# Graph attention with a residual and a layer norm on 8 cores: at most two loads of adj under way, the residual's rows loaded behind mask 52, the last two tiles masked in halves

## The chip, the cores and the metric

The kernel runs on all 8 cores of one Trainium2 chip. Each core computes 1,024 of the 8,192 destination nodes; the cores exchange nothing. The time is the device time of the slowest core, in microseconds (us). TensorE multiplies, VectorE and ScalarE do elementwise work, GpSimd issues the loads of adj and does a few elementwise operations, SyncE issues the other DMAs.

## The reference

```python
h_prime = (x @ weight.T).reshape(n, heads, f_out)          # x: 8192 x 128 f32, 4 heads x 32
alpha_src = jnp.sum(h_prime * att_src, axis=-1)
alpha_dst = jnp.sum(h_prime * att_dst, axis=-1)
C = alpha_src[None, :, :] + alpha_dst[:, None, :]
adj_t = adj_matrix.T[..., None]                            # adj: 8192 x 8192 f32 of zeros and ones
tau = adj_t * jnp.exp(jnp.maximum(0.2 * C, C))
att_weights = tau / jnp.sum(tau, axis=1, keepdims=True)
z = jnp.einsum('mnh,nhf->mhf', adj_t * att_weights, h_prime)
out = layernorm(x + z.reshape(n, heads * f_out) + bias)    # over the last axis, eps 1e-5
```

## The kernel before

exp(max(0.2 C, C)) is one of two products of a source factor and a destination factor, and the sign of C says which. So for each source tile (128 source nodes on the partitions; there are NT = 64, numbered jt or i from 0) the kernel makes fp8 masks "C > 0 and edge" of 128 x 1024 for each of four heads, and TensorE multiplies them, as weights, with weighted rows of h_prime (`feat`, f16, in a high and a low part). A fifth plane holds "C <= 0 and edge" for the last head, for destination tiles 2 to 7. The 1,024 destinations are DT = 8 destination tiles t, each with its own PSUM bank; all 64 source tiles add up in it.

**Masks.** For tile i ScalarE compares two or three heads (`compare`, L434, how many is in ACT_HEADS and, for the last ten tiles, in LAST_HEADS = 2, 3, 2, 3, ...), VectorE compares the other heads (L517). VectorE then makes the fifth plane (`other_edges`, L541) and ands four planes with the adjacency tile (`keep_edges`, L550), which raises `masks_ready` by one. In VectorE's program the order is other_edges(i-1), compare(i), keep_edges(i-1). Every four tiles both engines also prepare a piece of `feat` (L441, L557, L564). Masks lie in a ring of 8, so both wait on `tile_used` before they write the slot of tile i-8.

**Products.** `products(jt, t)` is one group of 10 matmuls: tile jt against destination tile t. TensorE goes tile by tile through tiles 0 to 59 (8 groups each), waiting for `masks_ready` ahead of each. The last four tiles (LAST_BY_TILE) are multiplied by destination: for t = 0 it takes tiles 60, 61, 62, 63, waiting for each one's mask, then t = 1, and so on. The last product of each t raises `sums_done`.

**Loads.** SyncE loads w, then x transposed in 8 chunks. GpSimd waits for chunk 6 and then issues one load per adjacency tile (L286), 128 x 1024 from f32 to fp8, into a ring of ADJ_RING = 16: the first 16 at once, then one as each tile is used. SyncE waits for 4 masks and loads the core's own rows of x (`xb`, 512 KB, L255) and the bias (64 KB, L256), which are needed at the very end only.

**Closing part.** Pairs of destination tiles are finished by VectorE (`attention_4` for the first, L674 to L694, `attention` for the others, L651 to L694), get xb added (GpSimd L297; the last pair L704), then moments (L710, L714), rstd and shift on GpSimd, normalising on ScalarE (L488; last pair VectorE L720) and a store per pair. GpSimd adds the bias to xb (L291, 2.35 us) once all masks are there.

## Time and profile before

| | |
|---|---|
| time, 3 runs | 249.75 us median (248.78 to 249.98) |
| profiled execution, own time | 248.64 us |
| its span (slowest core, first to last instruction) | 246.9 us (core 3) |
| spans of the 8 cores | 243.9 to 246.9 us |
| busy: TensorE, VectorE, ScalarE | 215.5 (87%), 222.6 (90%), 202.6 (82%) us |

A time is about 1.7 us over its span: work outside the first and last instruction. Engine shares are averages over a start phase (to about 40 us), the loop over tiles (to about 221 us) and the closing part; each part has its own limit. In the rows below, L numbers are lines of the kernel before; PE is TensorE, DVE is VectorE, ACT is ScalarE, POOL is GpSimd; "issue" stands for time in which the engine waited for nothing that the profile shows.

### The profile page before, as it was taken

What the parts mean: (1) busy time and instruction counts of PE and PEld (TensorE: products, weight loads), DVE (VectorE), ACT (ScalarE), POOL (GpSimd) and SP (SyncE); (2) the same over time, 40 slices, a digit from 0 to 9 for tenths busy, and PEclk for the clock granted to TensorE, in tenths of its full rate; (3) what the DMA queues carried; (4) which work ended last, traced back from release to release, by engine and by line L of the source; (5) the groups of instructions that cost most, each with busy time, mean ns of one, the idle gap of its engine ahead of it and who ended that gap; (6) DMA issues with size and microseconds to landing.
All of it is one profiled execution on the core that took longest, in us unless ns stands there. A gap on an engine that the chain in (4) does not pass through costs nothing.

```text
span 246.9 us, 11669 instructions; the slowest of 8 cores (243.9 to 246.9 us)
## 1 busy us (share of the span) xinstructions
PE 215.5 (87%) x5335; PEld 207.8 (84%) x5335; DVE 222.6 (90%) x364; ACT 202.6 (82%) x225; POOL 52.4 (21%) x93
## 2 busy tenths in 40 slices
PE   0799987778999999999999999999999999939900
PEld 0647987777999999999999999999999999929900
DVE  0679999999999999989999999999999999973880
ACT  2067998779999599999999999999999999980030
POOL 1009600200211122212222132222130000003451
PEclk9999999979999999999999999999999999976995
DMA  4996999997576757766676676766661000000011
GB/s 70 287 340 43 69 81 79 92 112 80 47 50 45 52 45 50 60 47 45 48 51 47 48 57 51 48 46 46 54 50 11 7 3 5 3 0 3 3 49 36
DMA packets 13264, 14.56 MB, mean 59 GB/s; under 512 B 1568, under 2 KB 12192, under 8 KB 13216
## 3 DMA queue, kind: packets, MB, share of 16 engines
q0 software_dynamic: 9216, 8.39, 48.1%
q1 hardware_dynamic: 3712, 5.44, 8.2%
q8 instruction: 41, 0.67, 1.1%
q14 instruction: 7, 0.06, 0.1%
q10 hardware_dynamic: 288, 0.00, 0.1%
HBM read 38.47 MB, written 0.52 MB: 158 GB/s over the span
## 4 chain that ended last, share of the span: by engine, by line
ACT 61%; DVE 17%; issue 10%; PE 6%; DMA 3%; POOL 0%; SPq 0%; POOLq 0%; ACTq 0%; DVEq 0%
ACT masks L434 56%; ACT feat L441 5%; DVE masks L517 3%; DMA feat<-in_xT 3%; DVE masks L550 3%; PE ps L349 2%; DVE val L557 2%; DVE x_max L605 2%; PE ps L382 2%; PE ps L361 1%; DVE feat L564 1%; PE ps L392 1%; DVE masks L541 1%; DVE stats L710 1%; DVE hs L694 1%
## 5 line engine op out<-in xcount | busy, mean ns | idle before, releaser
L382 PE MATMUL ps<-feat,masks 128*128 128x66 f16 x3328 | 184.3, 195 | 10.2 <-DVE masks L550 5.0
L434 ACT ACTIVATE masks<-d_rows,s_all 128x1024 fp8e4<-128x1024 f32 x161 | 169.3, 1135 | 0.1
L382 PEld LDWEIGHTS ps<-feat,masks 128*128 128x128 fp8e4 x3328 | 150.7, 99 | 12.1 <-DVE masks L550 6.5
L392 PE MATMUL ps<-feat,adj 128*128 128x99 f16 (+1 forms) x1024 | 135.2, 214 | 0.5 <-issue 0.5
L389 PE MATMUL ps<-feat,masks 128*128 128x66 f16 x768 | 87.2, 194 | 0.0
L550 DVE TENSOR_TENSOR masks<-masks,adj 128x1024 uint32<-128x1024 uint32 x64 | 77.9, 1217 | 3.5 <-ACT masks L434 3.3
L286 POOL DMA_DIRECT2D adj<-in_adj x64 | 41.9, 660 | 139.0 <-PE ps L392 122.6
L517 DVE TENSOR_SCALAR masks<-d_rows,s_all 128x1024 fp8e4<-128x1024 f32 x95 | 68.4, 744 | 0.8 <-ACT d_rows L455 0.8
L392 PEld LDWEIGHTS ps<-feat,adj 128*128 128x128 fp8e4 x1024 | 66.1, 97 | 0.7 <-issue 0.7
L389 PEld LDWEIGHTS ps<-feat,masks 128*128 128x128 fp8e4 x768 | 50.5, 98 | 0.0
L541 DVE SCALAR_TENSOR_TENSOR masks<-masks,adj 128x192 uint32<-128x192 uint32 x64 | 22.3, 348 | 0.1
L564 DVE TENSOR_TENSOR feat<-val,feat 128x1024 f16<-128x1024 f32 x16 | 19.8, 1242 | 0.0
L441 ACT ACTIVATE feat<-val 128x1024 f16<-128x1024 f32 x16 | 17.1, 1071 | 3.0 <-DVE val L557 3.0
L349 PE MATMUL ps<-w_ext,feat 128*128 128x136 f32 x128 | 18.0, 302 | 1.7 <-DMA feat<-in_xT 1.1
L557 DVE TENSOR_TENSOR val<-hs,wgt_n 128x1024 f32<-128x1024 f32 x16 | 19.4, 1217 | 0.0
L349 PEld LDWEIGHTS ps<-w_ext,feat 128*128 128x128 f32 x128 | 16.9, 208 | 2.2 <-DMA feat<-in_xT 1.4
L447 ACT ACTIVATE hs<-ps 128x408 f32<-128x408 f32 (+1 forms) x24 | 9.6, 479 | 10.9 <-PE ps L349 10.9
L488 ACT ACTIVATE hs<-hs,shift,rstd 128x128 f32<-128x128 f32 x6 | 2.6, 485 | 15.7 <-POOL shift L309 15.7
L605 DVE TENSOR_REDUCE x_max<-feat 128x1 f32<-128x1024 f32 x8 | 9.5, 1215 | 1.6 <-DMA feat<-in_xT 1.6
L291 POOL TENSOR_TENSOR xb<-xb,bias_rows 128x1024 f32<-128x1024 f32 x1 | 2.3, 2349 | 39.7 <-DVE masks L550 39.7
L361 PE MATMUL ps<-feat,w_rep 128*128 128x512 f32 x16 | 8.0, 660 | 0.0
L361 PEld LDWEIGHTS ps<-feat,w_rep 128*128 128x128 f32 x16 | 3.5, 227 | 3.9 <-issue 3.9
(69 smaller groups left out, 50.3 us busy)
## 6 DMA issues: line engine op xcount, KB each, us to landing
adj<-in_adj POOLq DMA_DIRECT2D x64, 128.0 KB, 4.6
feat<-in_xT SPq DMA_DIRECT2D x8, 512.0 KB, 10.7
xb<-in_x_own SPq DMA_DIRECT2D x1, 512.0 KB, 13.8
out_rows<-hs SPq DMA_DIRECT2D x4, 128.0 KB, 1.8
w_nat<-in_w_nat SPq DMA_DIRECT2D x1, 64.0 KB, 2.6
w_ext<-in_w_t SPq DMA_DIRECT2D x1, 64.0 KB, 3.7
bias_rows<-in_bias SPq DMA_DIRECT2D x1, 64.0 KB, 15.0
att<-in_att_src ACTq DMA_DIRECT2D x1, 0.5 KB, 3.1
```

Of the source, the lines that this page charges most:

```text
L286: gp.dma_start(adj8[:, i % ADJ_RING, :], adj[i * P:(i + 1) * P, :]).then_inc(adj_in[i % ADJ_RING], 16)
L349: mm = pe.matmul(ps[:, bank, place:place + EXT], x_cols[:, c, t * P:(t + 1) * P], w_ext[:, :], start=True, stop=True)
L382: pe.matmul(ps[:, t, h * HALF:(h + 1) * HALF], masks[:, slot, h, nodes], feat[:, jt, h, level * HALF:(level + 1) * HALF], start=jt == 0 an ...
L389: pe.matmul(ps[:, t, first:first + HALF], masks[:, slot, plane, nodes], by_level[:, jt, :, kind, h, :], start=False, stop=False, skip_grou ...
L392: mm = pe.matmul(ps[:, t, own * HALF:own * (HALF + V)], adj8[:, jt % ADJ_RING, nodes], by_level[:, jt, level, 1, 0:own, :], start=False, s ...
L434: op = act.activation(masks[:, i % RING, h, :], d_rows[:, h, :], ACT.Relu, bias=s_all[:, i, h:h + 1], saturate=False)
L441: act.activation(columns(tiles, 0, kind), v, ACT.Copy).then_inc(high_done, 1)
L517: return dve.tensor_scalar(masks[:, i % RING, h, :], d_rows[:, h, :], s_all[:, i, h:h + 1], 0.0, ALU.add, ALU.is_gt, saturate=False)
L541: dve.scalar_tensor_tensor(out=mask_words[:, slot, HEADS:HEADS + OWN_HEADS, words], in0=mask_words[:, slot, OWN:HEADS, words], scalar=EDGE ...
L550: dve.tensor_tensor(mask_words[:, slot, 0:HEADS, :], mask_words[:, slot, 0:HEADS, :], adj_words[:, i % ADJ_RING, :, :].to_broadcast([P, HE ...
L557: dve.tensor_tensor(v, h_of[:, tiles, :, :], wgt_n[:, kind, tiles, :].rearrange("p t (h o) -> p t h o", o=1) .to_broadcast([P, PIECE, HEAD ...
L564: dve.tensor_tensor(columns(tiles, 1, kind), v, columns(tiles, 0, kind), ALU.subtract).then_inc(rest_done, 1)
```

## The change

There are four edits. (1) GpSimd waits, before it issues load i, until load i-2 has landed, so at most two are under way. (2) SyncE waits for mask 52 instead of 4 before it loads xb and the bias. (3) The last two tiles (62, 63) are compared and masked in halves: first destinations 0 to 511 of both, then 512 to 1023 of both. That makes 66 mask steps of 64; ScalarE takes two heads in each of the four half steps, VectorE two. (4) TensorE multiplies the last four tiles by destination as before, but waits once for 64 mask steps ahead of t = 0 and once for 66 ahead of t = 4, in place of one wait per tile at t = 0. The closing part has the same steps in the same order, written out; GpSimd's addition of the bias waits for 66 mask steps.

```diff
+IN_FLIGHT = 2
+OWN_AFTER = 52
-LAST_BY_TILE = 4
+HALVED = 2
+BY_NODES = 4
+    STEPS = NT + HALVED
...
         def act_heads(i):
+            if i >= NT - HALVED:
+                return 2
...
+        def tile_of(i):
+            return i if i < NT else i - HALVED
+
+        def nodes_of(i):
+
+            if i < NT - HALVED:
+                return slice(0, ND)
+            return slice(0, ND // 2) if i < NT else slice(ND // 2, ND)
...
-            sp.wait_ge(masks_ready, 4)
+            sp.wait_ge(masks_ready, OWN_AFTER)
             sp.dma_start(xb[:, :, :], x_own.rearrange("(t p) k -> p t k", p=P)).then_inc(own_in, 16)
...
             for i in range(NT):
+                if i >= IN_FLIGHT:
+                    gp.wait_ge(adj_in[(i - IN_FLIGHT) % ADJ_RING], 16 * ((i - IN_FLIGHT) // ADJ_RING + 1))
                 if i >= ADJ_RING:
                     gp.wait_ge(tile_used, i - ADJ_RING + 1)
                 gp.dma_start(adj8[:, i % ADJ_RING, :], adj[i * P:(i + 1) * P, :]).then_inc(adj_in[i % ADJ_RING], 16)
-            gp.wait_ge(masks_ready, NT)
+            gp.wait_ge(masks_ready, STEPS)
...
-            for jt in range(NT - LAST_BY_TILE):
+            for jt in range(NT - BY_NODES):
                 tile_ready(jt)
                 for t in range(DT):
                     products(jt, t)
             for t in range(DT):
-                for jt in range(NT - LAST_BY_TILE, NT):
-                    if t == 0:
-                        tile_ready(jt)
+                if t == 0:
+                    pe.wait_ge(masks_ready, NT)
+                if t == DT // 2:
+                    pe.wait_ge(masks_ready, STEPS)
+                for jt in range(NT - BY_NODES, NT):
                     products(jt, t)
...
-            for i in range(EARLY_STEPS, NT):
+            for i in range(EARLY_STEPS, STEPS):
                 compare(i)
```

The end of VectorE's mask work, in program order, before: L517 compares one head, L541 makes the fifth plane, L550 is keep_edges; the first row belongs to tile 62.

```order
L517 TENSOR_SCALAR masks<-d_rows,s_all 128x1024 [waits s_ready,tile_used]
L517 TENSOR_SCALAR masks<-d_rows,s_all 128x1024
L550 TENSOR_TENSOR masks<-masks,adj 128x1024 [waits cmp_s,others_ready]
L541 SCALAR_TENSOR_TENSOR masks<-masks,adj 128x192 [waits adj_in14,cmp_v]
L517 TENSOR_SCALAR masks<-d_rows,s_all 128x1024 [waits s_ready,tile_used]
L550 TENSOR_TENSOR masks<-masks,adj 128x1024 [waits cmp_s,others_ready]
L541 SCALAR_TENSOR_TENSOR masks<-masks,adj 128x192 [waits adj_in15,cmp_v]
L550 TENSOR_TENSOR masks<-masks,adj 128x1024 [waits cmp_s,others_ready]
```

The same place now (L534 compares, L562 is other_edges, L572 is keep_edges); the first row is the first half of tile 62.

```order
L534 TENSOR_SCALAR masks<-d_rows,s_all 128x512 [waits s_ready,tile_used]
L534 TENSOR_SCALAR masks<-d_rows,s_all 128x512
L572 TENSOR_TENSOR masks<-masks,adj 128x1024 [waits cmp_s,others_ready]
L562 SCALAR_TENSOR_TENSOR masks<-masks,adj 128x64 [waits adj_in14,cmp_v]
L534 TENSOR_SCALAR masks<-d_rows,s_all 128x512 [waits s_ready,tile_used]
L534 TENSOR_SCALAR masks<-d_rows,s_all 128x512
L572 TENSOR_TENSOR masks<-masks,adj 128x4x128 [waits cmp_s,others_ready]
L562 SCALAR_TENSOR_TENSOR masks<-masks,adj 128x64 [waits adj_in15,cmp_v]
L534 TENSOR_SCALAR masks<-d_rows,s_all 128x512 [waits s_ready,tile_used]
L534 TENSOR_SCALAR masks<-d_rows,s_all 128x512
L572 TENSOR_TENSOR masks<-masks,adj 128x4x128 [waits cmp_s,others_ready]
```

Behind these rows VectorE still compares the second half of tile 63 and masks both second halves. The comparisons of tiles 62 and 63 were three full heads (1024 wide); they are now eight half heads (512 wide), and the 64th mask step is the last row shown, with 4 x 128 words instead of 1024.

The end of ScalarE's mask work, before: tiles 61, 62 and 63 with three, two and three heads.

```order
L434 ACTIVATE masks<-d_rows,s_all 128x1024 [waits s_ready,tile_used]
L434 ACTIVATE masks<-d_rows,s_all 128x1024 x2
L434 ACTIVATE masks<-d_rows,s_all 128x1024 [waits s_ready,tile_used]
L434 ACTIVATE masks<-d_rows,s_all 128x1024
L434 ACTIVATE masks<-d_rows,s_all 128x1024 [waits s_ready,tile_used]
L434 ACTIVATE masks<-d_rows,s_all 128x1024 x2
```

Now: tile 61 with three heads, then four half steps of two heads each.

```order
L450 ACTIVATE masks<-d_rows,s_all 128x1024 [waits s_ready,tile_used]
L450 ACTIVATE masks<-d_rows,s_all 128x1024 x2
L450 ACTIVATE masks<-d_rows,s_all 128x512 [waits s_ready,tile_used]
L450 ACTIVATE masks<-d_rows,s_all 128x512
L450 ACTIVATE masks<-d_rows,s_all 128x512 [waits s_ready,tile_used]
L450 ACTIVATE masks<-d_rows,s_all 128x512
L450 ACTIVATE masks<-d_rows,s_all 128x512 [waits s_ready,tile_used]
L450 ACTIVATE masks<-d_rows,s_all 128x512
L450 ACTIVATE masks<-d_rows,s_all 128x512 [waits s_ready,tile_used]
L450 ACTIVATE masks<-d_rows,s_all 128x512
```

Five full comparisons behind tile 61 have become eight half ones.

GpSimd's loads of adj before (the first row is the setup's last step; x_in6 is chunk 6 of x):

```order
L278 AFFINE_SELECT head_mask<-head_mask 128x4 [waits consts]
L286 DMA adj<-in_adj 128x1024 [waits x_in6]
L286 DMA adj<-in_adj 128x1024 x15
L286 DMA adj<-in_adj 128x1024 [waits tile_used] x48
L291 TENSOR_TENSOR xb<-xb,bias_rows 128x1024 [waits own_in,masks_ready]
```

and now, loads 12 to 17 (adj_in10 is the landing of load 10, adj_in15 that of load 15):

```order
L299 DMA adj<-in_adj 128x1024 [waits adj_in10]
L299 DMA adj<-in_adj 128x1024 [waits adj_in11]
L299 DMA adj<-in_adj 128x1024 [waits adj_in12]
L299 DMA adj<-in_adj 128x1024 [waits adj_in13]
L299 DMA adj<-in_adj 128x1024 [waits tile_used,adj_in14]
L299 DMA adj<-in_adj 128x1024 [waits tile_used,adj_in15]
```

Each load from the third on now waits for the landing of the one two places ahead; from load 16 on the wait on `tile_used` comes with it.

## Rows read from the trace of the kernel before

**Rows 1.** The page of the slowest core: busy time, slices, DMA queues, chain.

```profile
span 246.9 us, 11669 instructions; the slowest of 8 cores (243.9 to 246.9 us)
...
PE 215.5 (87%) x5335; PEld 207.8 (84%) x5335; DVE 222.6 (90%) x364; ACT 202.6 (82%) x225; POOL 52.4 (21%) x93
...
q8 instruction: 41, 0.67, 1.1%
...
ACT masks L434 56%; ACT feat L441 5%; DVE masks L517 3%; DMA feat<-in_xT 3%; DVE masks L550 3%; PE ps L349 2%; DVE val L557 2%; DVE x_max L605 2%; PE ps L382 2%; PE ps L361 1%; DVE feat L564 1%; PE ps L392 1%; DVE masks L541 1%; DVE stats L710 1%; DVE hs L694 1%
```

**Rows 2.** Span and clock of core 2.

```profile
core 2: 246.8 us, clock 0.964
```

**Rows 3.** Core 3, ScalarE by time: start us, duration us, line, operation, count.

```profile
195.26 26.09 ACT L434 ACTIVATE masks<-d_rows,s_all 128x1024 fp8e4<-128x1024 f32 x25
```

**Rows 4.** Core 3, VectorE by time; in brackets the idle time before and its releaser.

```profile
216.25 1.23 DVE L550 TENSOR_TENSOR masks<-masks,adj 128x1024 uint32<-128x1024 uint32 x1 [0.30 <-ACT masks L434]
217.40 0.35 DVE L541 SCALAR_TENSOR_TENSOR masks<-masks,adj 128x192 uint32<-128x192 uint32 x1
217.66 0.75 DVE L517 TENSOR_SCALAR masks<-d_rows,s_all 128x1024 fp8e4<-128x1024 f32 x1
218.34 1.23 DVE L550 TENSOR_TENSOR masks<-masks,adj 128x1024 uint32<-128x1024 uint32 x1
219.48 0.35 DVE L541 SCALAR_TENSOR_TENSOR masks<-masks,adj 128x192 uint32<-128x192 uint32 x1
221.45 1.22 DVE L550 TENSOR_TENSOR masks<-masks,adj 128x1024 uint32<-128x1024 uint32 x1 [1.63 <-ACT masks L434]
```

**Rows 5.** Core 3, TensorE by time, where it waits at the end.

```profile
216.20 0.42 PE L382 MATMUL ps<-feat,masks 128*128 128x66 f16 x8
...
222.73 0.62 PE L382 MATMUL ps<-feat,masks 128*128 128x66 f16 x8 [2.27 <-DVE masks L550]
```

**Rows 6.** Core 3, TensorE in stretches: us, busy (matmuls), granted clock, DMA share, GB/s.

```profile
222.70:226.00 3.30, 3.27 (x50) 0.50 0.02 5
...
229.00:234.00 5.00, 5.00 (x150) 1.00 0.01 3
```

**Rows 7.** Core 3, VectorE by time, closing part.

```profile
229.00 0.43 DVE L651 TENSOR_REDUCE d_rows<-ps 128x132 f32<-128x264 f32 x1 [0.51 <-PE ps L392]
...
241.39 0.60 DVE L720 TENSOR_SCALAR hs<-hs,mean_var,rstd 128x128 f32<-128x128 f32 x2 [1.09 <-POOL rstd L306]
```

**Rows 8.** Core 2, TensorE by time: its longest stalls.

```profile
50.40 0.23 PE L382 MATMUL ps<-feat,masks 128*128 128x66 f16 x2 [2.87 <-issue]
...
59.06 0.29 PE L382 MATMUL ps<-feat,masks 128*128 128x66 f16 x2 [2.49 <-issue]
```

**Rows 9.** Core 2, VectorE by time, last mask and closing part.

```profile
219.65 1.23 DVE L550 TENSOR_TENSOR masks<-masks,adj 128x1024 uint32<-128x1024 uint32 x1 [1.62 <-ACT masks L434]
...
228.91 0.43 DVE L651 TENSOR_REDUCE d_rows<-ps 128x132 f32<-128x264 f32 x1 [0.51 <-PE ps L392]
```

**Rows 10.** Core 2, TensorE in stretches, same columns as above.

```profile
51.00:54.00 3.00, 3.00 (x64) 0.63 0.92 94
```

**Rows 11.** Core 3, all engines in two stretches: each busy us, clock, DMA share.

```profile
30.00:50.00 20.00, 16.02 (x311) 15.40 (x310) 19.79 (x34) 17.46 (x30) 1.92 (x3) 1.00 1.06 84
70.00:180.00 110.00, 109.33 (x3072) 108.66 (x3069) 109.10 (x151) 107.51 (x107) 26.10 (x39) 1.00 0.68 50
```

**Rows 12.** DMA issues, core 3: KB, median us to landing; adj: ns min/median/max, first and last start.

```profile
adj<-in_adj POOLq DMA_DIRECT2D x64, 128.0 KB, 4.6
...
xb<-in_x_own SPq DMA_DIRECT2D x1, 512.0 KB, 13.8
L286 POOL DMA_DIRECT2D adj<-in_adj x64: 527/556/1067, 18.6 to 182.1; - x64
```

**Rows 13.** Core 3, one line of VectorE each: shapes, count, busy us, mean ns.

```profile
L694 DVE TENSOR_TENSOR hs<-hs,inv_den 128x256 f32<-128x256 f32 x4 | 1.7, 425 | 0.1
...
L720 DVE TENSOR_SCALAR hs<-hs,mean_var,rstd 128x128 f32<-128x128 f32 x2 | 0.6, 343 | 1.1 <-POOL rstd L306 1.1
```

More of the change, by code:

```diff
@@ L31 @@
 LOW_LAG = 2
-PART = 2
-LAST_BY_TILE = 4
+HALVED = 2
+BY_NODES = 4
+PARTS = ((0, 2), (2, 4), (4, 6), (6, 8))
 FIRST_OWN_PART = 1
@@ L74, in gat_resnorm @@
     NH = ND // BANK
-    NPART = DT // PART
+    NPART = len(PARTS)
+    STEPS = NT + HALVED
     assert K == P and HF == P and ND == CHUNK * P and HEADS == 4 and SUMS <= BANK and DT == 8
     assert NCH == 8 and HEADS * NT <= 256 and EXT <= 136
-    assert NT % RING == 0 and NT % ADJ_RING == 0 and RING <= ADJ_RING and LAST_BY_TILE <= RING
+    assert NT % RING == 0 and NT % ADJ_RING == 0 and RING <= ADJ_RING and HALVED <= BY_NODES <= RING
     assert (NT - X_TILE) * HEADS * SPAN * 2 >= NCH * ND * 4 and GROUPS[-1][0] * CHUNK <= X_TILE
@@ L216, in act_heads @@
             return FIRST_HEADS[i] if i < len(FIRST_HEADS) else ACT_HEADS[i % len(ACT_HEADS)]
-        def by_scalar(i):
-            return sum(act_heads(j) > 0 for j in range(i + 1))
+        def tile_of(i):
[4 more added lines that the diff above has]
+            return slice(0, ND // 2) if i < NT else slice(ND // 2, ND)
         def rows_needed(h):
@@ L230, in part @@
         def part(k):
-            return slice(k * PART, (k + 1) * PART)
+            return slice(*PARTS[k])
         def piece(n):
@@ L261, in _ @@
                     sp.wait_ge(norm_by_vector, 1)
-                sp.dma_start(out[k * PART * P:(k + 1) * PART * P, :].rearrange("(t p) k -> p t k", p=P),
+                sp.dma_start(out[PARTS[k][0] * P:PARTS[k][1] * P, :].rearrange("(t p) k -> p t k", p=P),
                              y[:, part(k), :]).then_inc(stored, 16)
@@ L396, in products @@
                     mm.then_inc(sums_done, 1)
-                elif t == DT - 1:
+                elif t == DT - 1 and jt < NT - BY_NODES:
                     mm.then_inc(tile_used, 1)
@@ L401, in tile_ready @@
                 pe.wait_ge(masks_ready, jt + 1)
-                if jt % PIECE == 0:
+                if jt % PIECE == 0 and jt < NT:
                     pe.wait_ge(rest_done, 2 * (jt // PIECE) + 2)
@@ L427, in compare @@
             def compare(i):
+                tile, nodes = tile_of(i), nodes_of(i)
                 if i >= RING:
-                    act.wait_ge(tile_used, i - RING + 1)
-                act.wait_ge(s_ready, group_of(i) + 1)
+                    act.wait_ge(tile_used, tile - RING + 1)
+                act.wait_ge(s_ready, group_of(tile) + 1)
                 if i == 0:
@@ L433, in compare @@
                 for h in range(act_heads(i)):
-                    op = act.activation(masks[:, i % RING, h, :], d_rows[:, h, :], ACT.Relu,
-                                        bias=s_all[:, i, h:h + 1], saturate=False)
+                    op = act.activation(masks[:, tile % RING, h, nodes], d_rows[:, h, nodes], ACT.Relu,
+                                        bias=s_all[:, tile, h:h + 1], saturate=False)
                 op.then_inc(cmp_s, 1)
@@ L516, in comparison @@
                     rows_there.add(h)
-                return dve.tensor_scalar(masks[:, i % RING, h, :], d_rows[:, h, :],
-                                         s_all[:, i, h:h + 1], 0.0, ALU.add, ALU.is_gt, saturate=False)
+                tile, nodes = tile_of(i), nodes_of(i)
+                return dve.tensor_scalar(masks[:, tile % RING, h, nodes], d_rows[:, h, nodes],
+                                         s_all[:, tile, h:h + 1], 0.0, ALU.add, ALU.is_gt, saturate=False)
             early = set()
@@ L528, in compare @@
                 if i >= RING:
-                    dve.wait_ge(tile_used, i - RING + 1)
-                dve.wait_ge(s_ready, group_of(i) + 1)
+                    dve.wait_ge(tile_used, tile_of(i) - RING + 1)
+                dve.wait_ge(s_ready, group_of(tile_of(i)) + 1)
                 for h in range(act_heads(i), HEADS - (i in early)):
@@ L648, in attention @@
                 tiles = part(k)
+                n = tiles.stop - tiles.start
                 dve.wait_ge(sums_done, tiles.stop)
@@ L653, in attention @@
                                   q_own[:, tiles, 0:OWN].rearrange("p t (h o) -> p t h o", o=1)
[L654 removed]
+                                  .to_broadcast([P, n, OWN, V]), ALU.mult)
                 dve.wait_ge(epi, before + 1)
@@ L722, in normalise_last @@
                 op.then_inc(norm_by_vector, 1)
-            for i in range(EARLY_STEPS, NT):
+            for i in range(EARLY_STEPS, STEPS):
                 other_edges(i - 1)
@@ L733, in _ @@
                     multiply(n)
-            other_edges(NT - 1)
-            keep_edges(NT - 1)
-            for k in range(NPART):
-                if k >= 2:
-                    moments(k - 2)
-                if k == NPART - 1:
-                    moments(k - 1)
-                if k < FIRST_OWN_PART:
-                    attention_4(k)
-                else:
-                    attention(k)
+            other_edges(STEPS - 1)
+            keep_edges(STEPS - 1)
+            attention_4(0)
+            attention(1)
+            moments(0)
+            attention(2)
+            moments(1)
+            moments(2)
+            attention(3)
             residual_last()
```

23 lines of the change are left out of this document (13 added, 10 removed).

## The prediction

> **What bounds the kernel now.** I read the page first: three engines are 82 to 90% busy, so shares alone decide nothing, but the chain that ended last runs through ScalarE's comparisons for 56% of the span [rows 1]. Then the engines by time. ScalarE makes its last 25 comparisons without a gap, 26.09 us, to 221.35 [rows 3]; VectorE waits for it 0.30 us at tile 61 and 1.63 us at the last tile [rows 4]. In the 110 us from 70 to 180 VectorE is busy 109.1, ScalarE 107.5, TensorE 109.3 [rows 11]: all three are balanced, and masks come at a fixed pace. Behind the last mask (221.45 + 1.22) TensorE starts tile 63 for t = 0 at 222.73 after 2.27 us of waiting [rows 5]. It then runs at half its clock, 1.2 GHz (0.50 granted), for 3.3 us, 50 matmuls or 5 groups, 0.66 us a group; at full clock 150 matmuls take 5.00 us, about 0.34 a group [rows 6]. VectorE starts its second closing pair at 229.00, when TensorE has finished t = 3, and from there needs 12.4 us to its last step at 241.39, with 1.09 of waiting for GpSimd's rstd [rows 7]. So on core 3 the path is: masks to 222.7, 13 product groups to 228.9, VectorE's closing part.
>
> Core 2 is as slow, 246.8 against 246.9 [rows 1, 2], for another reason. Its last mask starts 1.8 us earlier, at 219.65, yet its second closing pair starts at 228.91 [rows 9]: TensorE is late, not the masks. With 16 groups of 0.34 ahead of that time it finished tile 59 near 223.4. It lost time in stalls within a group, where no semaphore is waited on: 2.87 us before 50.40, 2.49 before 59.06 [rows 8], followed by a granted clock of 0.63 in the 3 us from 51 [rows 10]. I read these as waits for instructions: the instruction queue moves 41 pieces, 0.67 MB [rows 1], and 2 x 5335 TensorE instructions are most of them. At that time the DMA engines are full: share 1.06 from 30 to 50 against 0.68 from 70 to 180 [rows 11].
>
> **Edit 3 and 4, the halved tail.** I rebuild core 3 from VectorE's L550 of tile 61 at 216.25, which waits for ScalarE's third head of tile 61 and stays there. Distances from start to start before: L550 1.15, L541 0.26, L517 0.68 [rows 4]. Half sizes do not occur in the trace, so I bound them. A half comparison costs at least half, 0.34, at most the whole 0.68; the 128-wide tensor_scalar L720 takes 343 ns where two take 0.60, so 0.26 apart [rows 13], and a line from 128 (0.26) to 1024 (0.68) gives 0.44 for 512: taken. For half of L550: 425 ns at 256 elements (L694) and 1.22 at 1024 [rows 4, 13] give 0.69 busy at 512, distance 0.61; bounds 0.57 and 1.15. L541 at a third of its width: 0.15, bounds 0.09 and 0.26.
> From 217.40: L541 0.15, two comparisons 0.88, L550 0.61, L541 0.15, two comparisons 0.88, and the L550 that makes the 64th step, 0.69 plus 0.06 until TensorE starts: 3.4, so TensorE starts t = 0 at 220.8 instead of 222.73, 1.9 earlier. But it has not done the three groups of tiles 60 to 62 at t = 0 that before lay in its waits: 3 x 0.34 = 1.0 back. Before, 13 groups took 222.73 to 229.00 with the handover, 6.27; now 16 take 7.3, so VectorE starts the second pair at 228.05. **Net gain 0.95 us.** By the bounds of the half instructions (2 x L541, 4 comparisons, 2 x L550) the 3.4 could be 0.6 less or 2.2 more, so the gain lies between -1.3 and 1.55.
> What is late next: ScalarE needs 4 half comparisons for both first halves. Its distance is 26.09/25, about 1.05 [rows 3]; at half, 0.53 each, they end at 216.1 + 2.1 = 218.2, and even unshortened at 220.3, near the 220.1 at which they are wanted. The second halves are masked by about 223.2, 0.5 later than now, but TensorE needs them for t = 4 only at 228. GpSimd adds the bias as much later, to about 225.6, and its first residual is wanted only when VectorE is through with the first pair, just before 228. The closing order of VectorE is unchanged, so its 12.4 us stay. One head less on ScalarE in tile 63 is half of what makes the 1.63 us wait go; VectorE takes it over.
>
> **Edit 1, two loads under way.** Before, 16 loads start at once; one load keeps the engines busy for 0.68 x 110 / 39 = 1.9 us [rows 11] and lands 4.6 us after issue [rows 12]. With two under way and 4.6 us each, one lands every 2.3 us. Tiles are used every 2.8 us (39 loads in 110 us), so loads stay ahead. The last one is wanted by L541 at 219.48 [rows 4]; 64 loads in pairs from 18.6 on [rows 12] end after some 32.5 times the landing time L, so they are late above L = 6.2 us. Nothing else queues behind GpSimd's wait until the bias. Cost to the mask path: nothing, hidden by that lead; L550 takes its 1.22 us with the queues empty [rows 4] as with them full. What it can bring is on TensorE: with the engines' share nearer 0.8 (1.9/2.3) than 1.06, the stalls up to 59 should shrink.
> **Edit 2, xb behind mask 52.** The 512 KB took 13.8 us to land among the adj loads [rows 12]. It moves to about 190, after the last adj load has been issued (182.1), where it has 30 us until GpSimd wants it. Only the output stores queue behind it on SyncE, needed 40 us later. It takes a second stream out of the time of the stalls.
> On core 2 both edits together need to win back only 0.9 us for it to come in at 228.05 too, and 4.4 us to be bound by its masks (219.65 - 0.7 + 7.3 = 226.3). On core 3 they win nothing, since TensorE waits for masks there anyway.
> The Trainium skill, in "DMA: Bandwidth & Descriptors", section "Queues, rings and completion order", says that each DMA engine goes round-robin between queues a packet at a time. By that rule an instruction fetch never stands behind 16 loads, only behind one packet of them, and the depth of the adj queue would not matter; that is the first rival below.
>
> **The sum.** Slowest core 246.9 - 0.95 = 245.95, own time 248.64 - 0.95 = 247.7. The median of the runs shown lies 1.1 above the profiled execution. If the 1.1 is delay of TensorE of core 2's kind it goes; if it lies in the start phase it stays and gives 248.8. I take the middle: 248.2.
>
> **Rivals.**
> (a) TensorE's stalls stay. Fetches take turns with the load queue whatever its depth, and the engines are still busy with adj from 19 to over 60. For it: smaller stalls occur on core 2 also after 70 us, when at most two loads overlap. Against it: the longest ones all fall into the full stretch. Then core 2 stays at 246.8 and the gain is 0.1: 249.6.
> (b) Half instructions cost nearly as much as whole ones: the halved tail is worth nothing or loses up to 1.3. From the 248.2, without its 0.95: 249.1, and up to 250.5. Against it: the 128-wide and 256-wide rows [rows 13].
> (c) Slower: TensorE now waits in one piece from 216.5 to 220.8, with no group between, and comes back with a low clock for longer than 5 groups. Each further group at 1.2 GHz costs 0.32; from the third on the gain is gone, and with all 16 at 0.66 VectorE starts at 220.8 + 10.7 = 231.5, 2.5 later than before: 252.2. Against it: 2.27 us of waiting and half clock before it still ended after 3.3 us [rows 6].
> (d) Two loads are too few: landing above 6.2 us. At 6.5 the last tile is 10 us late: 259. The median of 4.6 speaks against it.
>
> **From cases to numbers.** Forecast 0.57, time 247.3 to 248.9; (a) 0.21; (b) 0.10; (c) 0.08; (d) 0.04. What a measurement of this kernel can tell from no change is about 0.5%, 1.25 us. Most of the forecast (0.50) and a little of (a) lie below 248.5: faster 0.53. Same 0.35: the rest of the forecast, (a) and half of (b). Slower 0.12: (c), (d). The range 246.9 to 249.9 holds the forecast, the lower bound of the half instructions (0.6 less), (a) and part of (b), and leaves out (c), (d) and the bad end of (b).
>
> **What the profile will show.** Right if: TensorE starts t = 0 4.5 us behind the start of VectorE's L550 of tile 61 (tile 63 started 6.5 us behind it before), with no product of tiles 60 to 63 ahead of that; four half comparisons on VectorE about 0.44 apart; no stall over 1.5 us near 50 and 58 on any core, and TensorE waiting for masks at the end on most of the cores, not on two or three; DMA share about 0.8 in 30 to 50. Wrong if VectorE waits for an adj landing anywhere, if stalls of 2 to 3 us remain, if the clock stays at 0.5 beyond 3.5 us behind the long wait, or if the slowest core's last mask starts later than 221.45 because the start phase became slower.

## The result, and the profile after

| | before | after |
|---|---|---|
| median of 20 runs each, us | 249.38 (247.69 to 253.59) | 248.12 (246.54 to 255.11) |
| ratio after/before | | 0.9954, 95% interval 0.9937 to 0.9971 |

The change makes the kernel 0.46% faster, 1.15 us of 249.38; the medians differ by 1.26, and the forecast was 248.2. The gain lies just inside the 0.5% taken as the bound between faster and same.

In the profiled execution core 0 was disturbed and took far longer than the others, as the rows of three cores show, and the ratios in this document leave such executions out. I read the other cores, and, for a page, a second profile of the same kernel.

```profile
core 0: 253.4 us, clock 0.973
...
core 3: 243.7 us, clock 0.973
...
core 5: 243.5 us, clock 0.982
```

That page, whose slowest core is core 5. It answers to [rows 1] (L395, L402 and L405 are the matmuls, L382, L389 and L392 before).

```profile
span 247.3 us, 11737 instructions; the slowest of 8 cores (242.8 to 247.3 us)
...
PE 213.6 (86%) x5335; PEld 205.3 (83%) x5335; DVE 224.1 (91%) x373; ACT 202.7 (82%) x228; POOL 48.7 (20%) x93
...
PE 62%; DVE 20%; issue 9%; DMA 4%; SPq 1%; POOL 0%; POOLq 0%; DVEq 0%
PE ps L395 36%; PE ps L405 17%; PE ps L402 8%; DVE masks L534 5%; DMA feat<-in_xT 4%; DVE masks L572 4%; DVE x_max L627 2%; DVE feat L586 2%; DVE val L579 2%; DVE masks L562 1%; SPq L263 1%; PE ps L362 1%; DVE stats L733 1%; DVE hs L717 1%; DVE hs L687 0%
```

Before, the chain that ended last ran 56% through ScalarE's comparisons; now, on this core, it runs through TensorE and "issue". So the slowest core of this profile is one whose TensorE is late, as core 2 was before. Two rows of its waits from 62 to 200 us (total, times, longest), then VectorE's `keep_edges` of tile 61 and its first closing step:

```profile
PE ps L395 <- issue: 7.9, 14, 1.2
PE ps L402 <- issue: 1.8, 3, 0.7
```

```profile
216.85 1.23 DVE L572 TENSOR_TENSOR masks<-masks,adj 128x1024 uint32<-128x1024 uint32 x1 [0.84 <-ACT masks L450]
...
226.62 0.43 DVE L697 TENSOR_TENSOR hs<-ps,q_own 128x264 f32<-128x264 f32 x1 [2.96 <-PE ps L405]
```

The stalls between instructions add up to 9.7 us in 17 pieces, none above 1.2, and the closing part begins 9.77 behind tile 61's mask. On a core without such lateness (core 5 of the first profile of the changed kernel) the same distance is 7.55. VectorE there, against [rows 4] and [rows 7] (L534 compares, L562 is `other_edges`, L572 `keep_edges`, L697 and L674 begin the first and second closing pair, L743 is the last step):

```profile
215.24 1.22 DVE L572 TENSOR_TENSOR masks<-masks,adj 128x1024 uint32<-128x1024 uint32 x1 [0.83 <-ACT masks L450]
216.38 0.22 DVE L562 SCALAR_TENSOR_TENSOR masks<-masks,adj 128x64 uint32<-128x64 uint32 x1
216.52 0.88 DVE L534 TENSOR_SCALAR masks<-d_rows,s_all 128x512 fp8e4<-128x512 f32 x2
217.31 0.69 DVE L572 TENSOR_TENSOR masks<-masks,adj 128x512 uint32<-128x512 uint32 x1
217.91 0.22 DVE L562 SCALAR_TENSOR_TENSOR masks<-masks,adj 128x64 uint32<-128x64 uint32 x1
...
221.36 0.69 DVE L572 TENSOR_TENSOR masks<-masks,adj 128x512 uint32<-128x512 uint32 x1
222.79 0.43 DVE L697 TENSOR_TENSOR hs<-ps,q_own 128x264 f32<-128x264 f32 x1 [0.74 <-PE ps L405]
...
225.55 0.43 DVE L674 TENSOR_REDUCE d_rows<-ps 128x132 f32<-128x264 f32 x1 [0.51 <-PE ps L405]
...
237.95 0.60 DVE L743 TENSOR_SCALAR hs<-hs,mean_var,rstd 128x128 f32<-128x128 f32 x2 [1.09 <-POOL rstd L319]
```

and TensorE's wait ahead of t = 0, with its clock in the 3 us behind it (us, busy, matmuls, clock, DMA share, GB/s), against [rows 5] and [rows 6]:

```profile
219.59 0.43 PE L395 MATMUL ps<-feat,masks 128*128 128x66 f16 x8 [0.88 <-DVE masks L572]
```

```profile
219.59:222.59 3.00, 3.00 (x80) 1.00 0.03 5
```

The half of `keep_edges` takes 0.69 us, the fourth half step begins 6.12 behind tile 61's mask (last mask before: 5.20). TensorE starts t = 0 4.35 behind tile 61's mask, where tile 63 started 6.48 behind it before, and here it waited only 0.88 us and kept its full clock. The closing part itself has not changed: 15.16 us from its first to its last step (222.79 to 237.95), as before on core 3 (226.23 to 241.39), whose first closing step was:

```profile
226.23 0.43 DVE L674 TENSOR_TENSOR hs<-ps,q_own 128x264 f32<-128x264 f32 x1 [3.56 <-PE ps L392]
```

Core 3's DMA share and loads, against [rows 11] and [rows 12], with GpSimd's waits for landings of adj and for used tiles (total us, times, longest):

```profile
30.00:50.00 20.00, 18.02 (x397) 17.65 (x397) 19.79 (x33) 16.83 (x29) 4.64 (x8) 1.00 0.82 53
70.00:180.00 110.00, 103.78 (x2842) 102.17 (x2839) 108.98 (x152) 107.54 (x107) 26.54 (x41) 0.98 0.71 53
```

```profile
adj<-in_adj POOLq DMA_DIRECT2D x64, 128.0 KB, 4.9
...
xb<-in_x_own SPq DMA_DIRECT2D x1, 512.0 KB, 4.9
...
L299 POOL DMA_DIRECT2D adj<-in_adj x64: 527/529/1230, 18.5 to 186.1; - x64
```

```profile
POOL adj L299 <- DMA adj<-in_adj: 113.5, 54, 4.5
...
POOL adj L299 <- PE ps L405: 14.4, 7, 3.1
```

The share fell from 1.06 to 0.82 early on and rose from 0.68 to 0.71 later. In 54 of 62 loads the wait for a landing came last: with two under way the cap binds nearly throughout, not only at the start. Before, no load waited for a landing.

**Stalls, in one table.** TensorE's idle time put down to "issue", summed over the timeline, mean of the cores (core 0 left out of "after"), us:

| | before 62 us | 62 to 120 | after 120 |
|---|---|---|---|
| before | 5.1 | 2.0 | 1.3 |
| after | 0.5 | 2.9 | 3.2 |
| after, the second profile | 0.4 | 2.0 | 3.6 |

The early stalls went, as forecast. The late ones grew, which was not. Where they fall can be read by setting two cores side by side. TensorE of core 1, then core 6, of the changed kernel:

```profile
82.44 0.32 PE L395 MATMUL ps<-feat,masks 128*128 128x66 f16 x5 [0.40 <-issue]
...
87.81 0.21 PE L405 MATMUL ps<-feat,adj 128*128 128x99 f16 x1 [0.74 <-issue]
...
93.84 0.20 PE L402 MATMUL ps<-feat,masks 128*128 128x66 f16 x1 [1.25 <-issue]
...
103.76 0.27 PE L395 MATMUL ps<-feat,masks 128*128 128x66 f16 x3 [0.71 <-issue]
```

```profile
82.28 0.32 PE L395 MATMUL ps<-feat,masks 128*128 128x66 f16 x5 [1.26 <-issue]
...
87.38 0.21 PE L405 MATMUL ps<-feat,adj 128*128 128x99 f16 x1 [0.47 <-issue]
...
93.68 0.20 PE L402 MATMUL ps<-feat,masks 128*128 128x66 f16 x1 [1.53 <-issue]
...
103.60 0.27 PE L395 MATMUL ps<-feat,masks 128*128 128x66 f16 x3 [0.69 <-issue]
```

On two cores the same instructions (same line, same count left in the group) are late, at the same times, by different amounts, and the distances are about 5, 6 and 10 us. With 41 pieces for 10,670 TensorE instructions [rows 1] a piece is about 260 instructions; a source tile has 160 and takes 2.8 us, so a piece lasts 4.6 us, near those distances. A stall sits at fixed places of the program, as the border of an instruction piece does; that it is the fetch of the piece is inferred from this. The Trainium skill, "Runtime: NRT & Kernel Launch", section "Instruction fetch mechanics", has instructions arrive in blocks of 256 and the crossing from one to the next mostly hidden. The 260 agree with it; hidden behind 62 us on all eight cores it is in one kernel below alone, the one whose loads stop.

### The profile page after: what moved, and what is told of

Read it like the earlier page. It is cut to its first block, busy times and chain, and to the rows that moved or that the text cites. A ratio compares the mean times of both kernels' runs of the same rounds, so it can differ in the third digit from the quotient of the medians.

```text
span 253.4 us, 11737 instructions; the slowest of 8 cores (243.5 to 253.4 us)
## 1 busy us (share of the span) xinstructions
PE 215.2 (85%) x5335; PEld 206.8 (82%) x5335; DVE 224.3 (89%) x373; ACT 202.4 (80%) x228; POOL 50.5 (20%) x93
## 4 chain that ended last, share of the span: by engine, by line
PE 76%; DVE 9%; issue 7%; DMA 3%; ACT 2%; POOL 0%; SPq 0%; POOLq 0%; DVEq 0%
PE ps L395 42%; PE ps L405 20%; PE ps L402 10%; PE ps L362 3%; DMA feat<-in_xT 3%; DVE x_max L627 2%; DVE masks L534 1%; PE ps L374 1%; ACT hs L463 1%; DVE stats L733 1%; DVE val L579 1%; DVE hs L717 1%; DVE masks L572 0%; DVE hs L687 0%; DVE hs L683 0%
## 5 line engine op out<-in xcount | busy, mean ns | idle before, releaser
L395 PE MATMUL ps<-feat,masks 128*128 128x66 f16 x3328 | 184.4, 194 | 11.2 <-issue 9.4
L450 ACT ACTIVATE masks<-d_rows,s_all 128x1024 fp8e4<-128x1024 f32 (+1 forms) x164 | 169.0, 1114 | 1.0 <-PE ps L405 0.9
L395 PEld LDWEIGHTS ps<-feat,masks 128*128 128x128 fp8e4 x3328 | 150.1, 98 | 15.0 <-issue 13.5
L405 PE MATMUL ps<-feat,adj 128*128 128x99 f16 (+1 forms) x1024 | 134.8, 213 | 3.1 <-issue 3.1
L402 PE MATMUL ps<-feat,masks 128*128 128x66 f16 x768 | 87.5, 194 | 2.9 <-issue 2.9
L572 DVE TENSOR_TENSOR masks<-masks,adj 128x1024 uint32<-128x1024 uint32 (+1 forms) x66 | 78.7, 1192 | 1.2 <-ACT masks L450 1.0
L534 DVE TENSOR_SCALAR masks<-d_rows,s_all 128x1024 fp8e4<-128x1024 f32 (+1 forms) x100 | 70.4, 732 | 2.4 <-PE ps L405 1.7
L299 POOL DMA_DIRECT2D adj<-in_adj x64 | 39.9, 624 | 150.4 <-DMA adj<-in_adj 97.0
L405 PEld LDWEIGHTS ps<-feat,adj 128*128 128x128 fp8e4 x1024 | 65.9, 97 | 2.8 <-issue 2.8
L402 PEld LDWEIGHTS ps<-feat,masks 128*128 128x128 fp8e4 x768 | 50.5, 98 | 2.3 <-issue 2.2
L562 DVE SCALAR_TENSOR_TENSOR masks<-masks,adj 128x192 uint32<-128x192 uint32 (+2 forms) x66 | 23.2, 351 | 0.1
L697 DVE TENSOR_TENSOR hs<-ps,q_own 128x264 f32<-128x264 f32 x1 | 0.4, 432 | 8.8 <-PE ps L405 8.8
```

The costliest lines, as they stand in the source:

```text
L299: gp.dma_start(adj8[:, i % ADJ_RING, :], adj[i * P:(i + 1) * P, :]).then_inc(adj_in[i % ADJ_RING], 16)
L395: pe.matmul(ps[:, t, h * HALF:(h + 1) * HALF], masks[:, slot, h, nodes], feat[:, jt, h, level * HALF:(level + 1) * HALF], start=jt == 0 an ...
L402: pe.matmul(ps[:, t, first:first + HALF], masks[:, slot, plane, nodes], by_level[:, jt, :, kind, h, :], start=False, stop=False, skip_grou ...
L405: mm = pe.matmul(ps[:, t, own * HALF:own * (HALF + V)], adj8[:, jt % ADJ_RING, nodes], by_level[:, jt, level, 1, 0:own, :], start=False, s ...
L450: op = act.activation(masks[:, tile % RING, h, nodes], d_rows[:, h, nodes], ACT.Relu, bias=s_all[:, tile, h:h + 1], saturate=False)
L534: return dve.tensor_scalar(masks[:, tile % RING, h, nodes], d_rows[:, h, nodes], s_all[:, tile, h:h + 1], 0.0, ALU.add, ALU.is_gt, saturat ...
```

## The experiments

Three theories. **A:** two limits held the kernel before, stalls of TensorE on some cores and masks with the tail on the others; both halves of the change are needed. **B:** the halved tail is the gain and the load edits add nothing. **C:** the long wait in one piece costs TensorE its clock, and work in the wait gives it back. Each group of kernels ran on one chip with the kernel before beside it. Since the time is that of the slowest of 8 cores and which one that is changes from execution to execution, I also give the mean span over cores and executions ("mean core"), with its standard error; it separates kernels better.

### First chip: one half alone

This chip granted most cores less. Core 7 of the kernel with the tail alone, TensorE in two stretches:

```profile
60.00:150.00 90.00, 89.68 (x2319) 0.81 0.63 46
...
200.00:222.00 22.00, 22.00 (x630) 1.00 0.01 4
```

0.81 from 60 to 150 us and next to no idle time: here TensorE is the limit on such a core, and its stalls count in full.

Tail alone:

```diff
-IN_FLIGHT = 2
-OWN_AFTER = 52
+IN_FLIGHT = 64
+OWN_AFTER = 4
```

> Edits 3 and 4 alone: halves and one wait per half, but adj loads as deep as before and xb behind mask 4. Theory A (two limits): the halved tail helps only the cores whose last mask is the limit, 2 to 2.5 us there; the cores whose TensorE is late from early stalls of 4 to 7 us stay at 246 to 247 us. The slowest core gains 0 to 0.5 us: ratio 0.998 to 1.000. Theory B (the tail is all of it, the loads matter to nobody): ratio 0.995 as for the whole change, and the early stalls of TensorE are no limit.

Edit 1 alone, and edit 2 alone, on the kernel before:

```diff
             for i in range(NT):
+                if i >= 2:
+                    gp.wait_ge(adj_in[(i - 2) % ADJ_RING], 16 * ((i - 2) // ADJ_RING + 1))
```

> Edit 1 alone. Theory A: TensorE's stalls before 62 us fall from about 5 us a core (mean over cores) to 1 or 2 (xb still loads there), those after 62 us rise from 3 to 6 or 7; fewer cores late by much; the cores with masks as limit unchanged at 246 to 247. Ratio 0.997 to 1.001. Theory B: stalls before 62 us unchanged, ratio 1.000.

```diff
-            sp.wait_ge(masks_ready, 4)
+            sp.wait_ge(masks_ready, 52)
```

> Edit 2 alone: xb and bias behind mask 52, 16 loads of adj deep as before. Theory A (xb is the second stream in the early stalls): the stall near 43 us, ahead of xb's issue, stays at 1 to 2 us; those near 50 and 58 us fall from 5 us together to 3 or less; a stall of up to 2 us comes near 195 us on some cores. Ratio 0.998 to 1.001. Rival: xb is innocent, early stalls stay at 5 us a core, ratio 1.000 to 1.003 for the late stall.

All edits again:

> All four edits, the changed kernel again, on the same chip as the three parts. Ratio 0.995 (0.993 to 0.997). Theory A: more than the sum of the parts, since each part takes one of two limits away. Theory B: equal to the tail alone.

| | median, us | ratio (95%) | mean core, us | stalls before 62 us |
|---|---|---|---|---|
| before | 252.33 | | 248.08 ± 0.15 | |
| tail alone | 252.47 | 1.0008 (0.9979 to 1.0036) | 247.85 ± 0.30 | 3.5 |
| edit 1 alone | 250.38 | 0.9897 (0.9867 to 0.9928) | 246.26 ± 0.18 | 2.4 |
| edit 2 alone | 249.47 | 0.9882 (0.9849 to 0.9916) | 246.07 ± 0.14 | 1.6 |
| all | 248.44 | 0.9835 (0.9803 to 0.9867) | 244.75 ± 0.12 | 0.1 |

For edit 1 alone the stalls are the mean of seven cores: core 4 of its profile ended at 253.8 us, 4.5 behind the next, and is left out. The kernel before was not profiled on this chip.

B falls on this chip: the tail alone gives nothing that can be measured, and each load edit alone gives over 1%. Moving xb, 512 KB once, gives as much as capping the 64 loads. What I had expected of A fell too: each load edit alone was to give nearly nothing (0.997 to 1.001) and all together more than the sum of the parts. The parts add up to 2.1% and the whole gives 1.65%. At this clock there is one limit on most cores, TensorE, and not two. The whole change gains 1.65% here against 0.46% where the clock is full.

### Second chip: how many loads, and none

Some cores at full clock, some at 0.81. Without edit 1 (`IN_FLIGHT = 64`), with four (`IN_FLIGHT = 4`), and all again:

> The changed kernel without edit 1 (adj loads 16 deep at the start), so it prices edit 1 on top of the others. Theory A: the first stall of 1 to 2.5 us near 43 us is back on every core, later stalls are fewer than in the changed kernel. At a clock of 0.86 the ratio is 0.987 to 0.990 (changed kernel 0.983); at full clock 0.993 to 0.998, since the stall near 43 costs what the later ones save. Rival: the depth of the adj queue does not matter, ratio equal to the changed kernel within 0.2%.

> The changed kernel with four loads of adj under way instead of two. Theory A: DMA share near 0.95 until 50 us, stalls before 62 us between 0.3 and 1.7 a core, later stalls fewer than with two, since the ring is full sooner. Ratio between the changed kernel and the one without edit 1, within 0.3% of both. Rival (only the number two matters because it leaves gaps): same as without edit 1.

> The changed kernel beside the next three. If the chip grants TensorE its full clock: ratio 0.995. If it grants 0.86 as the last chip did, TensorE is the limit on every core and its lost time counts in full: ratio 0.983.

Only the first 16 tiles of adj loaded, and reused, so the sums are those of another graph:

```diff
-            for i in range(NT):
+            for i in range(ADJ_RING):
...
-                dve.wait_ge(adj_in[place], 16 * (tile // ADJ_RING + 1))
+                dve.wait_ge(adj_in[place], 16)
```

> The changed kernel, but only the first 16 adjacency tiles are loaded; tile i of the rest uses tile i mod 16, so the sums are wrong and nothing is timed differently but the 48 missing loads. Theory A (stalls are instruction fetches that meet adj loads): no stall within a group after 60 us on any core, TensorE bound by masks on every core if the clock is full, slowest core 243 to 244 us, 1 to 2.5 us below the changed kernel. Rival (TensorE's fetches stall by themselves, at every block of instructions): stalls of 0.4 to 1 us every 5 us remain after 60 us and the time is that of the changed kernel.

| | median, us | ratio (95%) | mean core, us | stalls before 62 / 62 to 120 / after 120 |
|---|---|---|---|---|
| before | 251.63 | | 247.25 ± 0.19 | |
| all but edit 1 | 249.87 | 0.9946 (0.9906 to 0.9986) | 245.96 ± 0.12 | 1.7 / 0.4 / 1.0 |
| four loads | 249.67 | 0.9912 (0.9875 to 0.9948) | 245.64 ± 0.08 | 1.2 / 0.7 / 0.7 |
| all, two loads | 248.99 | 0.9878 (0.9829 to 0.9926) | 244.91 ± 0.19 | 0.0 / 0.3 / 0.9 |
| 16 loads in all | 246.51 | 0.9794 (0.9755 to 0.9833) | 241.88 ± 0.14 | 0.3 / 0.0 / 0.0 |

The early stalls are smaller with fewer loads under way: 1.7, 1.2, 0.0. The step from 1.7 to 1.2 is within the spread of the cores (0.6 to 2.9, and 0 to 3.2); with two loads all eight cores have none. Without later loads no core stalls once behind 62 us. Core 3 of that kernel is at full clock from 60 to 150 us, and TensorE's dearest group over the whole span (busy, mean ns, idle before it and its releasers) has not one "issue":

```profile
L395 PE MATMUL ps<-feat,masks 128*128 128x66 f16 x3328 | 183.4, 194 | 11.1 <-DVE masks L572 9.2 <-ACT hs L463 1.3
```

So the stalls behind 62 us come with the loads. On this chip they are small with the loads too, 1.2 us a core, and four of eight cores of the changed kernel have none; three of those four are at 0.81.

What the stalls cost can't be read off this kernel's time. Its mean core is 3.0 us shorter than that of the changed kernel, but most of that lies behind the last instruction of VectorE. In every other kernel each core's span ends 4.91 us behind that instruction; in this one it ends 2.2 to 2.3 us behind it. Core 3, with its span of 242.6:

```profile
239.72 0.60 DVE L743 TENSOR_SCALAR hs<-hs,mean_var,rstd 128x128 f32<-128x128 f32 x2 [1.09 <-POOL rstd L319]
```

That is 2.3 us after 240.32; on core 5 of the changed kernel above it is 4.9 us, 243.5 less 238.55. Why the end is shorter when 48 loads are missing no run shows. Some 0.4 of the 3.0 us is left for stalls and all else, so my expectation that nothing but the missing loads is timed differently was wrong.

This kernel is also the cleanest sight of the clock, since its cores at full clock are all caught up with the masks. Core 3 has the long wait in full (TensorE, then VectorE's first closing step):

```profile
219.01 0.62 PE L395 MATMUL ps<-feat,masks 128*128 128x66 f16 x8 [4.22 <-DVE masks L572]
...
223.61 0.64 PE L395 MATMUL ps<-feat,masks 128*128 128x66 f16 x8
```

```profile
224.51 0.43 DVE L697 TENSOR_TENSOR hs<-ps,q_own 128x264 f32<-128x264 f32 x1 [3.03 <-PE ps L405]
```

After 4.22 us of waiting all eight groups of t = 0 and 1 run at 0.66 us each, to 224.27: 5.26 us at half clock, where it was 3.3 before [rows 6]. The closing part begins 9.84 behind tile 61's mask (214.67), on the kernel before 9.98 on core 3. Cores 0, 1, 4 and 5, at 0.81 in the loop, did not catch up, did not wait long, and began it at 7.55. They ended first:

```profile
core 3: 242.6 us, clock 0.970
...
core 5: 240.6 us, clock 0.858
```

### Third chip: the load edits without the tail, and the wait filled

All cores at full clock. All edits again; edits 1 and 2 alone (their diffs above, both on the kernel before):

> The changed kernel beside the next three: ratio 0.995 where TensorE has its full clock on all cores, 0.983 to 0.988 where most cores run at a granted clock near 0.86.

> Edits 1 and 2 without the halved tail. Both take stalls out of TensorE's early part, so before 62 us no core stalls over 0.5 us. The tail as before: where TensorE has caught up with the masks, VectorE's first closing step comes 9.5 to 10 us behind its L550 of tile 61. If the tail's halving is worth what the caught-up cores show between them (0.2 to 2.4 us there, nothing where TensorE is late), this lies 0.1 to 0.5% above the changed kernel. Rival: the halving is worth nothing on the slowest core, equal within 0.1%.

The wait filled: TensorE multiplies tiles 60 and 61 for t = 0 and 1 as their masks come, then waits for 64 steps.

```diff
+            for jt in range(NT - BY_NODES, NT - HALVED):
+                tile_ready(jt)
+                for t in range(2):
+                    products(jt, t)
+            pe.wait_ge(masks_ready, NT)
...
-                if t == 0:
-                    pe.wait_ge(masks_ready, NT)
-                for jt in range(NT - BY_NODES, NT):
+                for jt in range(NT - HALVED if t < 2 else NT - BY_NODES, NT):
```

> The changed kernel, but TensorE multiplies tiles 60 and 61 for t = 0 and 1 before it waits for 64 mask steps. The same groups stand ahead of the end of t = 1, so nothing is lost on a core whose TensorE is late. Theory C (the long wait in one piece costs the clock: 4.2 us of waiting, then 0.50 granted, VectorE's first closing step 9.8 us behind L550 of tile 61 instead of 7.55): with 4 groups in the wait and only 4 behind it, that distance is 7.5 to 8.0 on caught-up cores, 2 us less; the time falls by 0.2 to 0.6% against the changed kernel. Rival: the late cores are the slowest ones nearly always, time equal within 0.1%.

The same with `BY_NODES = 5`:

> As the one before, with the last five tiles multiplied by destination instead of four. On a core whose TensorE is late t = 1 ends 6 groups (2 us) earlier, and VectorE's closing part of 15.2 us from there is the end, so 1.9 us less on the late cores; on caught-up cores 0 to 1 us more, from the low clock behind a longer wait. If late cores set the time, 0.3 to 0.7% below the one before; if caught-up cores do, 0 to 0.3% above.

| | median, us | ratio (95%) | mean core, us | stalls before 62 / 62 to 120 / after 120 |
|---|---|---|---|---|
| before | 249.06 | | 245.58 ± 0.06 | |
| edits 1 and 2 | 249.46 | 1.0001 (0.9973 to 1.0028) | 245.61 ± 0.09 | 0.6 / 3.2 / 2.9 |
| all | 248.56 | 0.9976 (0.9950 to 1.0002) | 244.82 ± 0.15 | 0.4 / 2.0 / 3.6 |
| wait filled | 247.85 | 0.9930 (0.9902 to 0.9958) | 244.09 ± 0.17 | 0.7 / 3.7 / 3.7 |
| filled, five tiles | 248.05 | 0.9937 (0.9908 to 0.9966) | 244.12 ± 0.15 | 0.2 / 2.4 / 4.1 |

At full clock the load edits give nothing: in these profiles they take 4.5 us of early stalls per core away and bring 2.8 us of later ones. That the rest, 1.7, does not show in the mean core I can only argue: a core caught up with its masks makes good an early stall in its waits, one lost late it does not. The tail's worth is 0.8 us of the mean core (244.82 against 245.61), and filling the wait adds 0.7. So B holds here as far as it was tested (the tail alone was not run on a chip at full clock), and on the first chip it fell: there stall time counted in full. Of A this much is left: edits 1 and 2 shorten the time only where TensorE is the limit.

With the wait filled, core 3 has no wait ahead of t = 0 at all, so it says nothing on the clock. VectorE from tile 61's mask to its second closing pair (L677) and its last step:

```profile
215.21 1.23 DVE L575 TENSOR_TENSOR masks<-masks,adj 128x1024 uint32<-128x1024 uint32 x1 [0.83 <-ACT masks L453]
...
221.32 0.69 DVE L575 TENSOR_TENSOR masks<-masks,adj 128x512 uint32<-128x512 uint32 x1
221.93 0.42 DVE L700 TENSOR_TENSOR hs<-ps,q_own 128x264 f32<-128x264 f32 x1
...
224.85 0.42 DVE L677 TENSOR_REDUCE d_rows<-ps 128x132 f32<-128x264 f32 x1
...
237.45 0.60 DVE L746 TENSOR_SCALAR hs<-hs,mean_var,rstd 128x128 f32<-128x128 f32 x2 [1.09 <-POOL rstd L319]
```

VectorE goes from its last mask into the closing part without idle time, 6.72 behind tile 61's mask, where the changed kernel's best cores have 7.55. The closing part is longer by 0.36 (15.52 for 15.16), so the last step comes 0.47 earlier, at 22.24 for 22.71.

A core that had caught up fully, and so waited both for tile 61's mask and for 64 steps, is core 5 with five tiles (TensorE, its 3 us behind the second wait, then VectorE's `keep_edges` of tile 61 and first closing step):

```profile
216.77 0.43 PE L395 MATMUL ps<-feat,masks 128*128 128x66 f16 x8 [0.56 <-DVE masks L575]
...
219.83 0.43 PE L395 MATMUL ps<-feat,masks 128*128 128x66 f16 x8 [2.13 <-DVE masks L575]
```

```profile
219.83:222.83 3.00, 3.00 (x84) 1.00 0.02 5
```

```profile
215.49 1.23 DVE L575 TENSOR_TENSOR masks<-masks,adj 128x1024 uint32<-128x1024 uint32 x1 [0.83 <-ACT masks L453]
...
222.21 0.43 DVE L700 TENSOR_TENSOR hs<-ps,q_own 128x264 f32<-128x264 f32 x1
```

Its wait is in two pieces, the clock is 1.00 behind them, and the closing part begins at 6.72, which is 3.1 less than where one piece of 4.22 is followed by half clock. The mechanism of C is shown by that. How much of the 0.7 us of the mean core it accounts for is not: in the profile of the changed kernel on this chip the five cores that waited came back at 1.00, and on such cores filling the wait gains 0.47 with no change of clock. I had expected 7.5 to 8.0 for the distance. Both fillings have a shorter mean core than both kernels; between four and five tiles the runs tell no difference, where I had expected one of up to 0.7%.

## Why the prediction was right in size, and where its steps failed

**Half instructions: right.** Forecast 3.4 from 217.40 to TensorE's start, that is 4.5 behind tile 61's mask; measured 4.35. A pair of half comparisons is 0.79 apart from the next step (forecast 0.88), the half `keep_edges` 0.69 busy and 0.60 apart (0.69 and 0.61), `other_edges` 0.14 (0.15). Rival (b) is out. ScalarE never held the half steps up: VectorE has no idle time from 216.38 to its last mask.

**Clock behind the wait: the term that failed.** The sum for core 3 kept five groups at half clock and charged the three groups that came back at 0.34 each. No core did that. Sorted by how long TensorE waited ahead of t = 0 (19 cores of four profiles of the changed kernel and of the one with 16 loads; the other cores were late and did not wait there):

| wait, us | clock in the 3 us behind | first closing step behind tile 61's mask |
|---|---|---|
| 0.16 to 1.39 (8 cores) | 1.00 | 7.54 or 7.55 (handover included, 0.74 idle) |
| 2.56, 2.69, 3.20, 3.30 | 0.75, 1.00, 0.65, 0.57 | 8.74, 7.55, 9.03, 9.01 |
| 3.94 once, else 4.22 (7 cores) | 0.50 | 9.75 to 9.84 |

The other runs with the halved tail and a single wait have eight such cores more: 1.95, 2.09, 2.87 and 2.93 us of waiting were followed by 1.00, and 3.03, 3.56, 3.92 and 4.23 by 0.50.

The kernel before has the same two kinds of core. Cores 1 and 3, which waited for tiles 61, 62 and 63, came back at 0.50 and began the closing part 9.85 and 9.98 behind tile 61's mask. Cores 4 and 7 waited for tile 63 alone, 0.32 and 0.54 us, came back at 1.00 and began it at 8.57 and 8.56. Core 4:

```profile
215.33 1.22 DVE L550 TENSOR_TENSOR masks<-masks,adj 128x1024 uint32<-128x1024 uint32 x1 [0.30 <-ACT masks L434]
...
223.90 0.43 DVE L674 TENSOR_TENSOR hs<-ps,q_own 128x264 f32<-128x264 f32 x1 [2.14 <-PE ps L392]
```

On the third chip, edits 1 and 2 without the tail show the same: I had expected 9.5 to 10 on the cores that had caught up, and of five that waited three have 8.56 or 8.57 and two 9.71 and 10.00.

So like against like the tail is worth 1.02 us where the clock stays full (7.55 for 8.57) and 0.01 to 0.14 where it halves (9.84 for 9.85 and 9.98). Against core 3 the long case works out exactly: TensorE starts 2.13 earlier (4.35 for 6.48), and all eight groups run at 0.66 where before five did, so three more groups take 1.98 back. That is the mechanism of rival (c), stopped at three further groups, the point at which I had said the gain is gone; it did not go on to 16. One of my signs of being wrong, a clock of 0.5 for more than 3.5 us behind the long wait, came true on such cores. The bounds of -1.3 to 1.55 varied the half instructions only and held no term for the clock. The forecast of 0.95 was made for a core of the long kind and is near the value of the other kind, which is luck. Averaged over eight cores on the third chip, of which some are late for other reasons, the tail measured 0.8.

**VectorE's second pair waiting for t = 3: right.** The second pair starts 2.76 or 2.77 behind the first on all cores of both kernels' first profiles. That is the eight groups of t = 2 and t = 3 at 0.345; VectorE's own work on the first pair takes 2.25, and the 0.51 ahead of L651 [rows 7] and of L674 above is the rest. With the wait filled, TensorE is ahead there, and VectorE, whose work on the first pair takes 2.92 on core 3 because one step is slower, starts the second pair (L677) with no idle time; a fixed handover would have left one. So on the path the eight groups of t = 0 and 1 and the eight of t = 2 and 3 both count, as the prediction had it.

**Stalls: half right.** Early ones fell from 5.1 to 0.5 per core, and none above 1.5 us stood near 50 or 58. But I looked only at the stretch in which 16 loads start at once and costed the loop behind it at nothing. There the cap binds too (54 waits), the share is 0.71, and stalls behind 62 us went from 3.3 to about 6 us a core in the full-clock profiles. I did not foresee this. "TensorE waiting for masks at the end on most cores" held for four of eight (cores 2 to 5), no more than before (cores 1, 3, 4 and 7); cores 1, 6 and 7 began the closing part 8.38 to 10.28 behind tile 61's mask instead of 7.55.

**Rival (a)** said that fetches take turns with the load queue whatever its depth. The Trainium skill's rule, in "DMA: Bandwidth & Descriptors", section "Queues, rings and completion order", would leave the early stalls as they were, since a fetch stands behind one packet of each other queue only. The traces disagree in that two loads under way meant less early stall than 16 (0.0 against 1.7). In favour of the rival, stalls behind 62 us stay while loads run and are gone without them. Its time of 249.6 was not reached, but at full clock its outcome, no gain from edits 1 and 2, is what the third chip showed. Why steady pairs of loads stall TensorE more often behind 62 us than the old pace of one load per used tile, at a nearly equal share, is open; no run separates it.

**Loads: right in effect.** They land in 4.9 us by the median (forecast 4.6, bound 6.2), the DMA share from 30 to 50 is 0.82 (about 0.8), the last is issued at 186.1 instead of 182.1, and VectorE waits for none between 30 and 222 us. xb lands in 4.9 us instead of 13.8 on core 3. Rival (d) is out.

**The size.** 1.15 us measured against the forecast 1.55 from the 249.75 shown. It is near for partly wrong reasons: I gave the slowest core 0.95 from the tail and a share of the rest to stalls; in fact edits 1 and 2 give nothing that can be measured at full clock (1.0001, 0.9973 to 1.0028), and the tail gives 0 to 1.0 on a core that waits for its masks, depending on the clock behind the wait.

## What to carry to other kernels

When work is moved out of a wait so that the wait becomes one piece, cost what comes behind it at either clock, group by group, and look for work to put into the wait: here that was worth as much again as the change (0.7 us of the mean core on the third chip, of which 0.47 on a waiting core is not the clock's). When traffic that causes stalls is spread out instead of removed, ask what it does in the stretch it is spread over; removing stalls in one place counts only if the total falls. For a kernel timed by its slowest core, compare the mean over cores too, and repeat on several chips before saying which edit pays. And compare like cores with like: the same tail looks worth 2.4 us if a core that kept its clock now is set against one that had lost it before. When work is left out to price it, look where the time went; here most of it was behind the last instruction and not in the loop.
